# A Mamba-style decoder layer: three projection tiles moved from the opening into the first quad, and the first quad's dt, dt*u and B*dtu made tile by tile

### What is the reference?

```python
proj = hidden @ W_in.T                      # 1024 -> 2 x 2048
x, gate = proj[..., :2048], proj[..., 2048:]
xc = conv_b + sum_j conv_w[:, j] * xpad[:, j:j+L, :]   # 4 taps, causal
x = silu(xc)                                # called u in the kernel
ssm = x @ W_x.T                             # 2048 -> 64 + 16 + 16: ts, Bm, Cm
ts, Bm, Cm = rms(ts), rms(Bm), rms(Cm)
dt = softplus(ts @ W_dt.T + b_dt)           # 64 -> 2048
A = -exp(A_log)                             # 2048 x 16
state = state * exp(dt*A) + (dt*u) * B_t    # scan over the 128 tokens, 16 state indices
y = sum_n state * C_t;  y = (y + x*D) * silu(gate);  out = y @ W_out.T
x = layernorm(x + out)
```

### What does the change do?

The opening makes X tiles 0 to 16, then dt of quad 0, then X tile 17. Tiles 18 and 19 get places in quad 0, whose list is now `OPENING` with 84 places in place of 100: no O places, and X-2 and X-1 (tiles 18 and 19) first. Four places of this list come before the transposes of index 0 (`HEAD = 4`). The `ssm` matmuls of tiles 14 and 15 come after the fifth matmul of tile 16 and no longer after tile 17; those of tiles 16/17 and 18/19 run in quad 0 at n = 1 and n = 5. Tiles 16 to 19 have their taps, silu and product with the sigmoid at new places in quad 0.

dt\*u of quad 0 is made by VectorE, one 128x512 tile after each dt tile (`dve_dtu`), and GpSimd makes B\*dtu of index 0 in four 128x512 pieces (`pool_opening`), each released to its scan. From quad 1 on these two are as before. The cross-quad waits on `dtu_ok` are renumbered accordingly.

```diff
+EARLY = DT + 2
+HEAD = 4
+OPENING = "X-2 X-1 Z0 X0 D0 Z1 X1 D1 D2 Z2 D3 X2 Z3 X3".split()
+OPEN = sum([(5, 4), (3, 3), (3, 3), (3, 3), (3, 3), (3, 3), (3, 3), (3, 3), (3, 3), (3, 3), (2, 3), (3, 3), (3, 3)], ())
...
         def pe_filler(pe, s, p):
-            sizes = SIZES[s % NQ]
+            sizes = SIZES[s % NQ] if s else (HEAD,) + OPEN
...
+                if s == 0 and n in (1, 5):
+                    pe.wait_ge(S["acc_ok"], kept(s, n, SPLIT))
+                    pe_ssm(pe, DT // 2 + n // 5)
...
+        def pool_opening(pool):
+            pool.wait_ge(S["brep_loaded0"], 16)
+            for i in range(QD):
+                pool.wait_ge(S["dtu_part"], i + 1)
+                nc.gpsimd.tensor_tensor(hb[0][:, i * GT:(i + 1) * GT], dtu[:, i, :], brep[0][:, 0, :], ALU.mult)\
+                    .then_inc(S["bm_part" if i < QD - 1 else "bm_ok"], 1)
...
+            if s > 0:
+                pool.wait_ge(S["dt_ok"], QD * (s + 1))
...
+                nc.gpsimd.tensor_tensor(dtu, dt[s % 2], uq[s % 2], ALU.mult).then_inc(S["dtu_ok"], 1)
...
+                if s == 0 and n in (1, 2, 5, 7):
+                    pool_u(pool, X - 4 + (1, 2, 5, 7).index(n))
...
+        def dve_dtu(dve, i):
+            dve.wait_ge(S["dt_ok"], i + 1)
+            dve.wait_ge(S["u_loaded0"], 16)
+            nc.vector.tensor_tensor(dtu[:, i, :], dt[0][:, i, :], uq[0][:, i, :], ALU.mult)\
+                .then_inc(S["dtu_part"], 1)
...
         def dve_scan(dve, U, i):
-            if i == 0:
+            if U == 0 and i < QD - 1:
+                dve.wait_ge(S["bm_part"], i + 1)
+            elif i == 0 or U == 0:
                 dve.wait_ge(S["bm_ok"], U + 1)
...
+            if s == 0 and n in (1, 5):
+                dve_ss_add(dve, DT // 2 + n // 5)
+            if s == 0 and n in (0, 2, 5, 7):
+                dve_taps(dve, X - 2 + (0, 2, 5, 7).index(n))
...
         def _(pe):
-            for m in range(LEAD):
+            for m in range(EARLY - 1):
                 for k in range(KC):
+                    if m == DT and k == KC // 2 + 1:
+                        pe_ssm(pe, DT // 2 - 1)
                     pe_tile(pe, "X", m, k)
                 if m % 2 == 1 and m >= 3:
                     pe_ssm(pe, (m - 3) // 2)
-                if m == 18:
-                    pe.wait_ge(S["pool_const"], 1)
-                    pe.wait_ge(S["ss_added"], DT // 2)
-                    pe_rows(pe, 0)
-                if m == LEAD - 2:
-                    pe.wait_ge(S["bt_rows"], 1)
+            pe.wait_ge(S["pool_const"], 1)
+            pe.wait_ge(S["ss_added"], DT // 2)
+            pe_rows(pe, 0)
             pe.wait_ge(S["rows_set"], 2)
             for i in range(QD):
                 pe_dt(pe, i)
-            pe.wait_ge(S["ss_added"], LEAD // 2 - 1)
+            for k in range(KC):
+                pe_tile(pe, "X", EARLY - 1, k)
+            pe_filler(pe, 0, 0)
...
         def _(dve):
-            for m in range(LEAD):
+            for m in range(DT):
                 dve_taps(dve, m)
...
-                if m == 17:
-                    dve_ss_stats(dve, 0)
-                if m == 18:
-                    dve_rows(dve, 0)
+            dve_ss_add(dve, DT // 2 - 1)
+            dve_ss_stats(dve, 0)
+            dve_rows(dve, 0)
+            dve_taps(dve, DT)
             for i in range(QD):
                 dve_dt(dve, i)
-            for i in range(2 * QD):
-                dve_scan(dve, i // QD, i % QD)
+                dve_dtu(dve, i)
+                if i > 0:
+                    dve_scan(dve, 0, i - 1)
+            dve_scan(dve, 0, QD - 1)
+            dve_taps(dve, DT + 1)
+            for i in range(QD):
+                dve_scan(dve, 1, i)
```

More of the change, by code:

```diff
@@ L66, with order @@
 SIZES = [sum(EVEN, ())] * (NQ - 1) + [sum(LATE, ())]
-SPACE = 100
+OPEN = sum([(5, 4), (3, 3), (3, 3), (3, 3), (3, 3), (3, 3), (3, 3), (3, 3), (3, 3), (3, 3), (2, 3), (3, 3), (3, 3)], ())
 FREED = {"X": "conv_done", "Z": "z_exp", "O": "r_added", "D": "dt_ok", "Y": "fin", "P": "ph_ok"}
+def order(s):
+    return ORDER[s % NQ] if s else OPENING
 def has_x(s):
@@ L75, in job @@
 def job(s, name):
-    kind, i = name[0], int(name[1])
+    kind, i = name[0], int(name[1:])
     if kind == "X" and s + 1 == NS and i > 1:
@@ L99, in jobs @@
 def jobs():
-    found = [("X", m) for m in range(LEAD)] + [("D", i) for i in range(QD)]
+    found = [("X", m) for m in range(EARLY - 1)] + [("D", i) for i in range(QD)] + [("X", EARLY - 1)]
     for s in range(NS):
-        found += [j for j in (job(s, name) for name in ORDER[s % NQ]) if j]
+        found += [j for j in (job(s, name) for name in order(s)) if j]
         found += [("Y", QD * s + i) for i in range(QD)]
@@ L116 @@
 wdt_loaded wo_loaded u_loaded0 u_loaded1 r_loaded brep_loaded0 brep_loaded1 brep_loaded2
-dt_mm dt_abs dt_exp dt_ln dt_ok dtu_ok cg_ok exp_ok bm_ok scan_ok t_done acc_ok part_ok sum_ok part2_ok sum2_ok yt_mm fin1 fin
+dt_mm dt_abs dt_exp dt_ln dt_ok dtu_part dtu_ok cg_ok exp_ok bm_part bm_ok scan_ok t_done acc_ok part_ok sum_ok part2_ok sum2_ok yt_mm fin1 fin
 z_mm z_copied z_exp z_ln z_sig z_ok o_mm r_added ln_stats ln_aggr ln_eps ln_rstd ln_shift ln_ok x1_stored
@@ L364, in sync_step @@
             sync_ahead(sp, "Z", Z[0], 1)
-            if has_x(s - 1) or s == 0:
+            if has_x(s - 1):
                 sync_store_u(sp, LEAD + QD * s - 1)
@@ L427, in sync_step, with sync_opening @@
                 sync_store_u(sp, X[2])
+        def sync_opening(sp):
+            X = LEAD
+            sync_ahead(sp, "X", X - 3, 0)
+            sync_ahead(sp, "X", X - 3, 1)
+            sync_u(sp, 1)
+            sync_wdt(sp, 1)
+            sync_ahead(sp, "X", X - 2, 0)
+            sync_store_u(sp, X - 4)
+            sync_b(sp, 0, 3)
+            sync_ahead(sp, "X", X - 2, 1)
+            sync_store_u(sp, X - 3)
+            sync_ahead(sp, "X", X - 1, 0)
+            sync_b(sp, 0, 4)
+            sync_ahead(sp, "X", X - 1, 1)
+            sync_ahead(sp, "Z", 0, 0)
+            sync_store_u(sp, X - 2)
+            sync_ahead(sp, "Z", 0, 1)
+            sync_b(sp, 0, 5)
+            sync_ahead(sp, "X", X, 0)
+            sync_ahead(sp, "X", X, 1)
+            sync_store_u(sp, X - 1)
+            sync_b(sp, 0, 6)
+            sync_ahead(sp, "Z", 1, 0)
+            sync_ahead(sp, "Z", 1, 1)
+            sync_ahead(sp, "X", X + 1, 0)
+            sync_b(sp, 0, 7)
+            sync_ahead(sp, "X", X + 1, 1)
+            sync_store_u(sp, X)
+            sync_ahead(sp, "Z", 2, 0)
+            sync_ahead(sp, "Z", 2, 1)
+            sync_b(sp, 1, 0)
+            sync_ahead(sp, "X", X + 2, 0)
+            sync_ahead(sp, "X", X + 2, 1)
+            sync_b(sp, 1, 1)
+            sync_store_u(sp, X + 1)
+            sync_ahead(sp, "Z", 3, 0)
+            sync_ahead(sp, "Z", 3, 1)
+            sync_ahead(sp, "X", X + 3, 0)
+            sync_b(sp, 1, 2)
+            sync_ahead(sp, "X", X + 3, 1)
+            sync_b(sp, 1, 3)
+            sync_store_u(sp, X + 2)
         def sync_store(sp, b):
@@ L530, in pe_filler @@
         def pe_filler(pe, s, p):
-            sizes = SIZES[s % NQ]
+            sizes = SIZES[s % NQ] if s else (HEAD,) + OPEN
             lo, hi = sum(sizes[:p]), sum(sizes[:p + 1])
             start = 0
-            for name in ORDER[s % NQ]:
+            for name in order(s):
                 found = job(s, name)
@@ L548, in pe_filler @@
                 start += STEPS[name[0]]
-            assert start == SPACE
+            assert start == sum(sizes)
         def pe_step(pe, s):
@@ L572, in pe_step @@
                 pe.wait_ge(S["scan_ok"], QD * (U + 1))
-                if n == 2 and (has_x(s - 1) or s == 0):
+                if s == 0 and n in (2, 6):
+                    pe.wait_ge(S["ss_added"], DT // 2 + 1 + n // 6)
+                if n == 2 and has_x(s - 1):
                     pe.wait_ge(S["ss_added"], (LEAD + QD * s) // 2)
@@ L578, in pe_step @@
                     pe.wait_ge(S["ss_added"], (LEAD + QD * s) // 2 + 1)
+                past = 1 if s == 0 else 0
                 turn(0)
                 turn(1)
-                pe_filler(pe, s, 2 * n)
+                pe_filler(pe, s, 2 * n + past)
                 turn(2)
                 turn(3)
-                if n == 1 and (has_x(s - 1) or s == 0):
+                if s == 0 and n in (1, 5):
+                    pe.wait_ge(S["acc_ok"], kept(s, n, SPLIT))
+                    pe_ssm(pe, DT // 2 + n // 5)
+                if n == 1 and has_x(s - 1):
                     pe.wait_ge(S["acc_ok"], kept(s, n, SPLIT))
@@ L592, in pe_step @@
                     pe_ssm(pe, (LEAD + QD * s) // 2)
-                pe_filler(pe, s, 2 * n + 1)
+                pe_filler(pe, s, 2 * n + 1 + past)
             pe.wait_ge(S["acc_ok"], KEPT * (s + 1))
@@ L794, in act_dt_abs @@
             act.wait_ge(S["dt_mm"], j + 1)
-            after(act, "dtu_ok", s - 1)
+            if s == 2:
+                act.wait_ge(S["dtu_part"], QD)
+            after(act, "dtu_ok", s - 2)
```

(134 more changed lines are left out.)

### What does the profiler show before the change?

How to read it: one execution, slowest core, us unless ns; L and a number is a source line. 1 busy time by engine, 2 the same in 40 slices (tenths; PEclk the granted TensorE clock), 3 DMA queues, 4 the chain that set the end, 5 groups by cost and what they waited for, 6 DMA issues and landing times.

```text
span 3011.6 us, 35283 instructions
## 1 busy us (share of the span) xinstructions
PE 2738.4 (91%) x11120; PEld 1565.7 (52%) x11120; DVE 2549.7 (85%) x3521; ACT 1693.9 (56%) x2848; POOL 1925.6 (64%) x884
## 2 busy tenths in 40 slices
PE   8968899999989999998999887888889999999996
PEld 4535555555555555555555454455544555555553
DVE  2359899999999999999999999999957777777775
ACT  2347566565655657566565654655625555555553
POOL 1159897888969888896988987989822122122121
PEclk9989899999999999999999998999899999999998
DMA  5432323534242343424333332322311121121110
GB/s 175 133 100 81 100 90 102 144 89 135 84 157 91 109 135 100 123 88 152 111 92 92 99 91 89 126 83 74 98 42 64 56 70 49 56 70 49 56 63 21
DMA packets 132876, 281.32 MB, mean 93 GB/s; under 512 B 12528, under 2 KB 12656, under 8 KB 132224
## 3 DMA queue, kind: packets, MB, share of 16 engines
q1 hardware_dynamic: 132736, 279.59, 30.2%
HBM read 245.86 MB, written 33.69 MB: 93 GB/s over the span
## 4 chain that ended last, share of the span: by engine, by line
PE 54%; DVE 31%; issue 9%; ACT 5%; POOL 1%; DMA 0%; DVEq 0%; POOLq 0%; ACTq 0%; SPq 0%
DVE arena L1259 17%; PE banks L473 15%; PE banks L497 9%; DVE arena L1275 7%; PE banks L567 7%; PE banks L703 4%; PE banks L660 4%; PE banks L616 3%; PE banks L641 3%; PE banks L510 2%; PE banks L671 2%; ACT banks L1020 2%; PE banks L631 2%; DVE arena L1215 1%; PE banks L710 1%
## 5 line engine op out<-in xcount | busy, mean ns | idle before, releaser
L1183 POOL TENSOR_TENSOR arena<-arena 128x2048 f32<-128x2048 f32 x256 | 1163.0, 4543 | 81.4 <-PE banks L567 81.4
L1259 DVE TENSOR_TENSOR_SCAN arena<-banks,arena 128x512 f32<-128x512 f32 x1024 | 1184.2, 1202 | 20.9 <-POOL arena L1183 17.9
L1020 ACT ACTIVATE banks<-arena,a_sb 128x508 f32<-128x508 f32 x1024 | 696.9, 684 | 734.5 <-DVE arena L1259 734.1
L473 PE MATMUL banks<-arena 128*128 128x512 f32 x2048 | 951.1, 602 | 11.3 <-DMA arena<-in_xT 8.4
L567 PEld LDWEIGHTS banks<-ident,arena 128*128 128x128 f32 x4096 | 493.5, 146 | 416.3 <-issue 194.7
L567 PE MATMUL banks<-ident,arena 128*128 128x128 f32 x4096 | 576.2, 284 | 136.7 <-DVE arena L1275 69.9
L473 PEld LDWEIGHTS banks<-arena 128*128 128x128 f32 x2048 | 372.4, 194 | 363.3 <-issue 360.2
L1275 DVE SCALAR_TENSOR_TENSOR arena<-banks,cg,arena 128x512 f32<-128x512 f32 x640 | 452.0, 736 | 70.7 <-PE banks L567 70.1
L497 PE MATMUL banks<-arena 128*128 128x512 f32 x1024 | 473.1, 601 | 5.6 <-DMA arena<-in_WoutT 4.3
L1129 POOL TENSOR_TENSOR arena<-arena 128x512 f32<-128x512 f32 x240 | 306.9, 1279 | 203.3 <-ACT arena L848 201.9
L1196 POOL TENSOR_TENSOR arena<-arena 128x512 f32<-128x512 f32 x128 | 141.3, 1104 | 453.1 <-DVE arena L1431 453.0
(11 more groups left out here) (137 smaller groups left out, 2980.2 us busy)
## 6 DMA issues: line engine op xcount, KB each, us to landing
arena<-b_scratch SPq DMA_DIRECT2D x128, 512.0 KB, 5.1
arena<-in_WinX SPq DMA_DIRECT2D x128, 256.0 KB, 2.9
arena<-in_WinZ SPq DMA_DIRECT2D x128, 256.0 KB, 2.7
arena<-in_WoutT SPq DMA_DIRECT2D x32, 1024.0 KB, 5.6
u_scratch<-arena SPq DMA_DIRECT2D x64, 256.0 KB, 5.1
arena<-u_scratch SPq DMA_DIRECT2D x16, 1024.0 KB, 9.4
arena<-x_scratch SPq DMA_DIRECT2D x32, 512.0 KB, 3.5
arena<-in_xT SPq DMA_DIRECT2D x14, 1024.0 KB, 7.7
```

The costliest lines, as they stand in the source:

```text
L473: last = nc.tensor.matmul(home(kind, i), wr[w % 2][:, k, :], x[:, k, :], start=(k == 0), stop=(k == KC - 1))
L1020: nc.scalar.activation(by_seq(bank(i % 2))[:, :, 1:SEQ], by_seq(dt[s % 2][:, i, :])[:, :, 1:SEQ], ACT.Exp, scale=a_sb[:, QD * q + i, n:n + ...
L1183: nc.gpsimd.tensor_tensor(hb[n % 4].rearrange("p (i t) -> p i t", i=QD), dtu, brep[pair % 3][:, n % 2:n % 2 + 1, :].broadcast_to([P, QD, G ...
L1259: nc.vector.tensor_tensor_scan(h, bank(i % 2), h, 0.0, ALU.mult, ALU.add)\
```

### How fast was the old version?

| | |
|---|---|
| median of 3 runs | 3014.36 us (3012.97 to 3014.8) |
| the profiled execution: time, span | 3013.76 us, 3011.6 us |
| PE busy | 2738.4 us (91%) |
| DVE busy | 2549.7 us (85%) |
| POOL busy | 1925.6 us (64%) |
| ACT busy | 1693.9 us (56%) |
| chain that ended last, by engine | PE 54%, DVE 31%, issue 9%, ACT 5%, POOL 1% |
| PE matmuls of X and Z tiles (L473) | 951.1 us, x2048 |
| DVE scans (L1259) | 1184.2 us, x1024, 1202 ns each |
| POOL B\*dtu (L1183) | 1163.0 us, x256, 4543 ns each |

### What happened to the run time?

The kernel needs nearly the same time, 0.29% less.

| | before | after |
|---|---|---|
| median | 3012.97 us (7 runs, 3009.59 to 3014.8) | 3004.66 us (7 runs, 3001.94 to 3005.13) |
| span of the profiled execution | 3011.6 us | 3003.1 us |
| PE, DVE, ACT, POOL busy | 2738.4, 2549.7, 1693.9, 1925.6 us | 2738.3, 2557.0, 1693.8, 1921.2 us |

The ratio is 0.9971, with a 95% interval of 0.996 to 0.9983: 8.3 us faster by the medians. 21 us were forecast, and the time lies above the range, 2985 to 3003 us.

A forecast was written before the change was run, and what follows sets the result against it. The opening was taken as bound by one chain: X tiles on TensorE, rows, dt, dt*u, B's product, first scan. 27 us won less 6 us given back made 21 us, predicting 2993 us, range 2985 to 3003.

The forecast's parts named there:

- 27 us won at the start of quad 0: Start of quad 0: B's product of index 1 done at about 169.5 us against 196, 27 us earlier, pacing quad 0.
- the rows' copy at 148 us: Opening: the rows copied at about 148 us, 12 us earlier than in the kernel before.
- the first scan at 160: End of the opening: first scan estimated at 160 us, 32 us earlier than in the kernel before.
- B's product of index 1 done at 169.5: Start of quad 0: this product, behind a u product, done at about 169.5 us against 196 us.
- The mechanism: Opening: rows copied 12 us earlier, B's rows stored at once, product and scan following tile by tile.
- The `ssm` matmuls of tiles 14 and 15: Opening, TensorE: no longer waiting for tile 17, they were put at about 139 us, when u of tile 15 is ready.
- The give-back: Quad 0: 6 us of the 27 us charged as lost to the work moved into it.
- VectorE's moved work at 5 us: Quad 0: two more tiles' taps and an add on VectorE, 5 us.
- 12 us of TensorE's work: Quad 0: one and a half tiles and two ssm sums, 12 us, taken into TensorE's idle time.
- The rival to the forecast: Packed quad 0: engine waits at 16 indices, 2 us each, lose 32 us, about 3022 us; slower given 0.03.

### Why was the prediction right in its direction and wrong in its size?

The forecast was 21 us faster: 27 us won at the start of quad 0, less 6 us given back in it. Measured were 8.3 us by the medians; in the traces 22.7 us were won and 16.6 us given back by the end of quad 0. (Each trace is of one execution. Behind quad 0 the changed kernel gained another 2.4 us with the same instructions; no cause for this in the change was found.)

**The opening.** The prediction had the rows' copy at 148 us, the first scan at 160 and B's product of index 1 done at 169.5. The profiled execution had 151.30, 161.37 and 173.41 us. The mechanism was right: the copy came 8.3 us earlier, B's rows went to memory 0.7 us behind it and no longer 11.4 us, and the scans followed tile by tile. At product 1 3.9 us of the forecast lead were missing. The `ssm` matmuls of tiles 14 and 15 could not start at 139: TensorE stood 3.20 us for u of tile 15 and began them at 141.48, at half clock, so that they took 3.73 us and not 1.92:

```profile
141.00:145.00 4.00, 3.52 (x16) 3.52 (x17) 0.00 (x0) 0.00 (x0) 0.43 (x1) 0.50 0.00 0
```

(busy times of PE, PEld, DVE, ACT, POOL in this window, and behind them the granted clock, 0.50, the lower of the two levels, 1.2 GHz). This differs between executions of the same opening: in three of six the matmuls began at 139.9 to 140.2 us, took 2.20 to 2.56 us, and the copy came at 148.5 to 148.6, as forecast. In two of those three, GpSimd made product 0 in four pieces, and product 1 was done at 170.7 us; here is the line of one:

```profile
166.16 4.53 POOL L1340 TENSOR_TENSOR arena<-arena 128x2048 f32<-128x2048 f32 x1
```

So some 2.7 of the 3.9 us are the execution's. About half of the other 1.2 us lies between the copy and product 1: the four pieces of product 0 are spread over 8 us (159.77 to 167.69 in the changed kernel), since dt of the third tile stood behind the first scan in VectorE's order. In the third of them, with the pieces left out of the changed kernel, product 1 ended at 173.56 us. So at the same opening the pieces are worth 2.9 us of the lead; the moved tiles and the earlier store bring the rest.

**The give-back is the step that failed.** I compared busy sums with the window (VectorE 117.16 of 126 us, TensorE 103.24), added the moved work to them and charged 6 us. Measured were 16.6. The main cause of the small gain is that quad 0, from the end of product 1 to its y transposes, took 140.9 us and no longer 124.4, and two steps of the new order, each put right singly, account for 3.9 and 3.3 us of it, more than the whole charge. By the leads at VectorE's weighings, 3.9 us were lost by index 0, 4.9 from there to index 3 (the stretch with the taps of both moved tiles), 2.6 to index 8, 3.6 between index 8 and 9, and 1.5 behind. What the runs showed of them, the way being the time from the first scan to the first y transpose:

- 3.9 us: u of tile 17 stood ahead of product 2 in GpSimd's order. Tile 17's silu waits on VectorE's taps and on ScalarE, so GpSimd stood 3.93 us and then made u before a product that all scans of index 2 wait for. With u of tile 17 behind product 2 alone, the way fell from 153.0 to 149.0 us and the kernel took 2999.07 us.
- 3.3 us: one dt step of quad 1 stood one index too late. Tile X22 reuses that dt's bank, TensorE takes its instructions in the order of the program and stood 3.28 us, and VectorE then waited 2.97 us for the transposes behind it. With that step one index earlier alone, the way was 149.7 us and the kernel took 3000.94 us.
- 1.7 us at least: VectorE's taps of the two moved tiles, 2.27 and 2.28 us. With 3.1 us of them left out the weighings from index 3 to 8 came 1.7 us earlier, while 1.3 us of new waiting for TensorE arose at index 1. The way fell by 3.0 us and the kernel took 3000.53 us, but 1.3 us of this stood behind the stop of the item above, where TensorE ran at a higher granted clock in this execution. I had put VectorE's moved work at 5 us inside the charge of 6.
- The rest, up to 7.7 us, is not tested singly, nor were the edits run together, so that the items add up is not shown. The ssm add is 0.5 us of it. In the changed kernel's trace VectorE waits for TensorE 10.1 us in quad 0 against 3.9 before; the late dt step explains 3.0 us of that, the waits of 2.47 us at index 2, 1.31 at index 4 and 1.20 at index 7 are the largest of the others. That TensorE's list holds VectorE at index 1 and 2, early in the quad, where the moved tiles stand, two runs showed: there, time saved on VectorE came back as a longer wait for TensorE (1.31 us with the taps left out, 1.5 us with a copy moved away, below). From 187 to 253 us TensorE was busy 62.30 of 66 us, although its mean over the quad looked free:

```profile
187.00:253.00 66.00, 62.30 (x261) 35.72 (x259) 59.88 (x68) 43.69 (x72) 50.92 (x23) 0.99 0.31 88
253.00:310.00 57.00, 42.09 (x178) 26.59 (x176) 50.99 (x58) 35.85 (x59) 51.94 (x22) 0.83 0.23 69
```

TensorE's idle time of quad 0 lies in the second window, behind index 8, where the moved tiles are not. The kernel before showed this already, index 0 to 8 and then index 9 to the y transposes:

```profile
201.00:267.00 66.00, 57.24 (x242) 33.91 (x240) 63.48 (x72) 44.56 (x75) 56.36 (x23) 0.93 0.31 98
267.00:320.00 53.00, 39.47 (x171) 24.26 (x170) 49.80 (x56) 34.80 (x56) 52.75 (x22) 0.85 0.29 89
```

The prediction put 12 us of TensorE's work into "idle time"; the stretch that took it had 8.8 us, and VectorE had 2.5 us there for the 5 us of its own.

The times of these kernels do not separate the items: the intervals of their ratios to the kernel before (0.9936 to 0.997 with u of tile 17 later, 0.994 to 0.9973 with dt earlier) overlap that of the changed kernel. All four executions with u of tile 17 later took 2998.41 to 3000.36 us and those with dt earlier 2998.79 to 3002.68, against 3001.94 to 3005.13 for the changed kernel. The shares rest on the ways, one execution each.

**A suspect that was none.** The copy of C's factors grew to 4.11 us and stands on the chain of waits at 179 us. Moved into the opening, it took 0.18 us, and the way stayed at 153.1 us: the scans of index 2 waited 2.72 us for product 2, and the 1.5 us by which they still started earlier went into a longer wait for TensorE at the weighing of index 2 (3.94 us in place of 2.47). A long instruction on the chain is worth nothing if other waits take up its time.

**The rival to the forecast**, that engines wait for each other at each of the 16 indices, 2 us each and at half clock, and make the kernel slower, did not come as a whole, but its waits did: quad 0 grew by 16.6 us, about 1 us an index with the moved work included, and not at half clock throughout (0.99 granted from 187 to 253 us). They belonged in the middle of the range and not at its far end. Its price of 3022 us was also no sum of its terms: 3014 less 27 and plus 32 is 3019, and with the 6 us charged as well 3025.

**Which half brought it.** With dt\*u and B\*dtu made tile by tile, and all 20 tiles left in the opening, the kernel took 0.9977 of the time before (3006.34 us), and with the three tiles moved alone 0.9976 (3006.76 us); together they gave 0.9971, a gain larger than each but smaller than their sum. In the traces the leads at the first y transpose are 3.3 and 5.1 us for the halves and 6.1 for the whole, whose rows' copy came 2.7 us later in the profiled execution than in that of the move alone (151.30 and 148.58). The changed kernel with the copy of C's factors moved besides, whose way is that of the whole change, had its rows' copy at 148.46 us and a lead of 8.7 us, and 3.3 and 5.1 are 8.4. Whether the halves add up or share a part stays open: the traces would have them add up, the medians not.

### What carries over to other kernels?

Work moved from a stage into the idle time of the next is not paid by the sum of its busy times: find, for each engine of the next stage, what each moved instruction stands in front of, since an in-order engine turns a late input into a wait of everything behind it. Here one GpSimd step and one dt step, each one index off its best place, cost 3.9 and 3.3 us of the 16.6 us that the quad grew by. And measure the idle time where the work will stand: in the kernel before, TensorE was free for 8.8 of 66 us in the part that took the tiles and for 13.5 of 53 us behind it, and VectorE for 2.5 and 3.2 us.

### What did the runs show of the hardware that I had not expected?

VectorE's copy of 128x64 fp32 from SBUF to SBUF takes 0.17 to 0.18 us when GpSimd is idle or between instructions, but beside a running GpSimd product it ends with that product: started at 179.00 us, it ended at 183.11, and the first of GpSimd's three products that began at 178.55 ended at about 183.04 (a third of 13.48 us). In three other kernels that left the copy there it took 4.10 us each time. Before, it was started at 201.07 beside a GpSimd product of 1.28 us that began at 200.57 and ended at 201.85, and the copy ended at 201.90. VectorE's scans and its multiply-adds with PSUM show no such hold beside the same products (a scan takes about 1.2 us throughout). The Trainium skill, in "SBUF — State Buffer", section "SBUF: two separate sides", states that VectorE and GpSimd share a port pair under an exclusive lock: of a GpSimd instruction and a VectorE instruction of a kind that needs the pair, the one that starts first keeps it to its end, and the other is blocked. The durations of the copy, 4.11 and 0.83 us, agree.

The other was the opening's own spread: with the same instructions up to there, the rows' copy came at 148.46, 148.58, 148.59, 151.13, 151.13 and 151.30 us in six profiled executions, so near two values, about 2.6 us apart. About 1.3 us of this is there before 133 us (the `ssm` matmuls of the pair before started at 130.48 to 130.74 or at 131.85 to 132.04), and the rest is the length of the `ssm` matmuls of tiles 14 and 15, 2.20 to 2.56 or 3.73 us. What sets either is not shown.
